# Segment maxima merged with carry rows picked by a TensorE product, the right layer product made a stage earlier, and batch-norm sums taken group by group

**Trace summary.** One profiled execution on the slowest core, in us unless ns is written; L12 is line 12 of the kernel. 1 busy time (PEld: TensorE's weight loads), 2 busy tenths in 40 slices (PEclk: granted clock), 3 DMA queues, 4 the chain that ended last, 5 costly groups with the idle time before them and its releaser, 6 DMA issues. The chain is left out here.

```text
span 4644.8 us, 68383 instructions
## 1 busy us (share of the span) xinstructions
PE 3043.4 (66%) x14965; PEld 2162.0 (47%) x14966; DVE 2845.7 (61%) x4909; ACT 1423.9 (31%) x3833; POOL 2344.8 (50%) x2672
## 2 busy tenths in 40 slices
PE   4789999999994468996000000000758889999988
PEld 2345555555552255554000000000636569999976
DVE  5879999999983753226344444443234338888842
ACT  1523333333330032222000000000243138888841
POOL 1377777777753700000677777776710543333354
PEclk9989999999996758998555555555866999999999
DMA  4767777777764500001566666665403148788853
GB/s 126 253 184 221 225 221 221 225 221 222 224 194 146 158 20 0 0 0 48 174 208 209 207 206 210 208 207 187 119 20 149 66 137 238 237 237 237 237 159 104
DMA packets 542423, 774.29 MB, mean 167 GB/s; under 512 B 66644, under 2 KB 439661, under 8 KB 542363
## 3 DMA queue, kind: packets, MB, share of 16 engines
q1 hardware_dynamic: 437003, 472.20, 31.6%
q0 software_dynamic: 105360, 301.40, 22.3%
HBM read 486.33 MB, written 287.05 MB: 167 GB/s over the span
## 5 line engine op out<-in xcount | busy, mean ns | idle before, releaser
L829 POOL DMA_INDIRECT xl<-xl_tab,gather_index x832 | 836.2, 1005 | 300.4 <-issue 196.3
L1563 POOL DMA_INDIRECT mb<-xp_tab,max_gather_index x784 | 750.5, 957 | 240.5 <-issue 221.1
L1606 PE MATMUL ft<-ident,last_max 128*128 128x128 f32 x2 | 0.7, 432 | 1006.1 <-PEq L1532 1006.1
L799 PE MATMUL segment_sum<-xl,same 128*128 128x260 f32 x1664 | 479.6, 412 | 53.7 <-ACT state L861 41.9
L1606 PEld LDWEIGHTS ft<-ident,last_max 128*128 128x128 f32 x2 | 0.3, 202 | 1006.5 <-issue 1006.5
L768 PE MATMUL zp<-xl,ident 128*128 128x512 f32 x832 | 439.7, 610 | 18.2 <-DVE q L915 10.3
L2221 PE MATMUL eh<-xt,ew_split 128*128 128x256 f32 x2736 | 397.9, 281 | 8.3 <-DVE xt L2297 8.3
L2335 POOL CAST ew_split<-ew_raw 128x256 fp32r<-128x256 f32 x458 | 211.7, 463 | 374.3 <-DVE ew_split L2293 225.3
L2206 PE MATMUL ey<-ew_split,eh_split 128*128 128x256 f32 x2736 | 395.0, 280 | 0.2 <-DVE eh_split L2311 0.2
L771 PE MATMUL zp<-xr_hi,onehot 128*128 x832 | 385.0, 485 | 0.0
L1585 DVE SCALAR_TENSOR_TENSOR mb<-mb,keep 128x256 f32<-128x256 f32 x672 | 326.5, 486 | 90.2
(11 more groups left out here) (435 smaller groups left out, 6453.4 us busy)
## 6 DMA issues: line engine op xcount, KB each, us to landing
soft_tab<-state SPq DMA_DIRECT2D x208, 528.0 KB
max_tab<-mb SPq DMA_DIRECT2D x112, 896.0 KB
ew_raw<-in_L_ffn_W1p SPq DMA_DIRECT2D x228, 256.0 KB, 4.9
ew_raw<-in_L_ffn_W2p SPq DMA_DIRECT2D x114, 256.0 KB, 5.0
ew_raw<-in_L_ffn_W2p SPq DMA_DIRECT2D x57, 512.0 KB, 6.3
dlb<-dl_tab SPq DMA_DIRECT2D x104, 256.0 KB, 4.4
slot_x<-slot_zeros SPq DMA_DIRECT2D x19, 768.0 KB, 19.9
xs<-slot_x SPq DMA_DIRECT2D x57, 256.0 KB, 3.9
```

Of the source, the lines that this page charges most:

```text
L799: nc.tensor.matmul(ob[t % 2][:, 0:XW], same[:, t, :], xl[:, k, t, :], start=True, stop=True).then_inc(s_o, 1)
L829: pool.indirect_dma_start(xl[:, k, t, :], None, xl_tab, bass.IndirectOffsetOnAxis(ix[:, k, t:t + 1], 0)).then_inc(s_row[k][t // HS], 16)
L1563: pool.indirect_dma_start(mb[:, b, t, :], None, xp_tab, bass.IndirectOffsetOnAxis(ix[:, b, t:t + 1], 0)).then_inc(s_mrow[b], 16)
```

**Old kernel.**

| what | value |
|---|---|
| time, median of 3 runs | 4644.37 us (4642.67 to 4645.29) |
| the profiled execution, its own time | 4646.41 us |
| span of its profile | 4644.8 us |
| last instruction of the maximum stage on VectorE ends | 3219.04 us |
| first gather of the group stage is issued | 3236.56 us |
| last ReLU of the group stage ends | 3410.71 us |
| `bn_stats` | 3411.11 to 3427.21 us |
| granted TensorE clock, mean of the span | 0.813 |

**Computes.**

```python
x = _layernorm(x)
loops = jnp.arange(n); src = jnp.concatenate([edge_index[0], loops]); dst = jnp.concatenate([edge_index[1], loops])
xp = jax.nn.relu(x @ W_proj.T + b_proj)
agg = jax.ops.segment_max(xp[src], dst, num_segments=n)
out = jax.nn.relu(agg @ W_l.T + b_l + x @ W_r.T)
mean, var = jnp.mean(out, axis=0), jnp.var(out, axis=0)
out = (out - mean) * jax.lax.rsqrt(var + BN_EPS) * gamma + beta
```

**Modification.**

- The carry rows stay in SBUF (`mcrow`). A one-hot matrix per tile (`carry_onehot`, 49 tiles of 128x128) is made at the start of the maximum stage by TensorE and VectorE; in the group stage a product with it puts each node's carry row into PSUM. The table `max_carry`, its store and its 49 gathers go.
- The layer weights are loaded and turned in the maximum stage; there TensorE also makes the right product of XT with W_r in 14 pieces of 448 columns, and ScalarE writes it with the bias over XT.
- The carry block and the group block become one, written without loops. The gathers have three group buffers and read their indices where they lie. Per group VectorE takes one wide maximum with the own rows and seven with PSUM; the left product is made in two halves of 448 columns, VectorE adds it to XT, and ScalarE applies the ReLU in place.
- `bn_stats` runs one group behind, in the group stage.

```diff
...
+        comb = ExitStack()
+        wt = sb("wlr_t", [P, 2, KF, F], c=comb)
+        bl = sb("bl", [P, KF], c=comb)
+        hot = sb("carry_onehot", [P, NT, P], c=comb)
+        SC = 250
+        NSC = N // SC
+        assert N % SC == 0
+        bn6 = sb("bn6", [P, KF, NSC, 6], c=comb)
...
+            quads = [slice(t, min(t + HB, NT)) for t in range(0, NT, HB)]
...
+            @block.tensor
+            def _(pe):
+                pe.wait_ge(s_mrf, 1)
+                for n, w in enumerate(quads):
+                    if n >= 2:
+                        pe.wait_ge(s_hot, n - 1)
+                    for t in range(w.start, w.stop):
+                        m = nc.tensor.matmul(cb[n % 2][:, t - w.start, :], mrf[:, t:t + 1].broadcast_to([P, P]), ident[:, :],
+                                             start=True, stop=True)
+                    m.then_inc(s_mrb, 1)
...
+                pe.wait_ge(s_lwt, 2)
+                for n in range(NHG):
+                    if n >= 2:
+                        pe.wait_ge(s_rx, n - 1)
+                    for o in range(KF):
+                        for k in range(KF):
+                            m = nc.tensor.matmul(rb[n % 2][:, o, 0:GW], wt[:, 1, k, o * P:(o + 1) * P],
+                                                 XT[:, k, n * GW:(n + 1) * GW], start=(k == 0), stop=(k == KF - 1))
+                    m.then_inc(s_rp, 1)
...
+                for n in range(NHG):
+                    act.wait_ge(s_rp, n + 1)
+                    for o in range(KF):
+                        m = nc.scalar.activation(XT[:, o, n * GW:(n + 1) * GW], rb[n % 2][:, o, 0:GW], ACT.Identity,
+                                                 bias=bl[:, o:o + 1])
+                    m.then_inc(s_rx, 1)
...
+                nc.vector.tensor_copy(mrf[:, :], max_run[:, :]).then_inc(s_mrf, 1)
+                for n, w in enumerate(quads):
+                    dve.wait_ge(s_mrb, n + 1)
+                    nc.vector.tensor_scalar(hot[:, w, :], cb[n % 2][:, 0:w.stop - w.start, :], node[:, 0:1], None,
+                                            ALU.is_equal).then_inc(s_hot, 1)
+                dve.wait_ge(s_hot, len(quads))
...
+        NM = 3
...
+            @block.gpsimd
+            def _(pool):
+                for t in range(NT):
+                    g, j = t // TU, t % TU
+                    if g >= NM and j == 0:
+                        pool.wait_ge(s_at, (g - NM + 1) * TU)
+                        alone(pool)
+                    pool.indirect_dma_start(ge[:, g % NM, j, :], None, max_tab,
+                                            bass.IndirectOffsetOnAxis(max_end[:, t:t + 1], 0)).then_inc(s_sg[g % NM], 16)
...
+                def carry(t):
+                    if t >= 2:
+                        pe.wait_ge(s_ag, t - 1)
+                    nc.tensor.matmul(cp[t % 2][:, 0:F], hot[:, t, :], crow[:, :], start=True, stop=True).then_inc(s_cp, 1)
+                def turn(t):
+                    pe.wait_ge(s_ag, t + 1)
+                    if t >= 2:
+                        pe.wait_ge(s_as, t - 1)
+                    for k in range(KF):
+                        m = nc.tensor.transpose(tb[t % 2][:, k * P:(k + 1) * P], ge[:, t // TU % NM, t % TU, k * P:(k + 1) * P],
+                                                ident[:, :])
+                    m.then_inc(s_at, 1)
+                def products(g):
+                    pe.wait_ge(s_as, (g + 1) * TU)
+                    for n in range(2):
+                        if g:
+                            pe.wait_ge(s_la, 2 * g - 1 + n)
+                        for o in range(KF):
+                            for k in range(KF):
+                                m = nc.tensor.matmul(ob[n][:, o, 0:GW], wt[:, 0, k, o * P:(o + 1) * P],
+                                                     agt[:, g % 2, k, n * GW:(n + 1) * GW], start=(k == 0), stop=(k == KF - 1))
+                        m.then_inc(s_lp, 1)
+                carry(0)
+                for t in range(NT):
+                    if t + 1 < NT:
+                        carry(t + 1)
+                    turn(t)
+                    if t % TU == 1 and t > TU:
+                        products(t // TU - 1)
+                products(NG - 1)
...
+            @block.scalar
+            def _(act):
+                def relu(g):
+                    for n in range(2):
+                        cols = slice((2 * g + n) * GW, (2 * g + n + 1) * GW)
+                        act.wait_ge(s_la, 2 * g + n + 1)
+                        nc.scalar.activation(XT[:, :, cols], XT[:, :, cols], ACT.Relu).then_inc(s_lo, 1)
+                for t in range(NT):
+                    g, j = t // TU, t % TU
+                    act.wait_ge(s_at, t + 1)
+                    if g >= 2 and j == 0:
+                        act.wait_ge(s_lp, 2 * (g - 1))
+                    nc.scalar.activation(agt[:, g % 2, :, j * P:(j + 1) * P], tb[t % 2][:, 0:F].rearrange("p (k n) -> p k n", k=KF),
+                                         ACT.Copy).then_inc(s_as, 1)
+                    if g and j == 4:
+                        relu(g - 1)
+                relu(NG - 1)
...
+                def add(g):
+                    for n in range(2):
+                        cols = slice((2 * g + n) * GW, (2 * g + n + 1) * GW)
+                        dve.wait_ge(s_lp, 2 * g + n + 1)
+                        nc.vector.tensor_tensor(XT[:, :, cols], XT[:, :, cols], ob[n][:, :, 0:GW], ALU.add).then_inc(s_la, 1)
+                chunks = lambda g: (g + 1) * TU * P // SC
+                def stats(g):
+                    dve.wait_ge(s_lo, 2 * g + 2)
+                    for n in range(chunks(g - 1), min(chunks(g), NSC)):
+                        for k in range(KF):
+                            v(nc.vector.bn_stats(bn6[:, k, n, :], XT[:, k, n * SC:(n + 1) * SC]))
+                for t in range(NT):
+                    g, j = t // TU, t % TU
+                    b = g % NM
+                    if j == 0:
+                        dve.wait_ge(s_ow[g % 2], 16 * (g // 2 + 1))
+                        dve.wait_ge(s_sg[b], 16 * TU * (g // NM + 1))
+                        nc.vector.tensor_tensor(ge[:, b], ge[:, b], ox[:, g % 2], ALU.max).then_inc(s_om, 1)
+                        dve.wait_ge(s_om, g + 1)
+                    dve.wait_ge(s_cp, t + 1)
+                    nc.vector.tensor_tensor(ge[:, b, j, :], ge[:, b, j, :], cp[t % 2][:, 0:F], ALU.max).then_inc(s_ag, 1)
+                    if g and j == 3:
+                        add(g - 1)
+                    if g and j == TU - 1:
+                        stats(g - 1)
+                add(NG - 1)
+                stats(NG - 1)
...
-                    for j in range(TU):
-                        for buf, ix, tab in ((ge, ie, max_tab), (gc, ic, max_carry)):
-                            pool.indirect_dma_start(buf[:, b, j, :], None, tab,
-                                                    bass.IndirectOffsetOnAxis(ix[:, b, j:j + 1], 0)).then_inc(s_sg[b], 16)
...
-                    v(nc.vector.tensor_tensor(ge[:, b], ge[:, b], gc[:, b], ALU.max))
-                    v.wait()
-                    nc.vector.tensor_tensor(ge[:, b], ge[:, b], ox[:, b], ALU.max).then_inc(s_ag, 1)
...
-                        for o in range(KF):
-                            m = nc.tensor.transpose(tb[s][:, (k * KF + o) * P:(k * KF + o + 1) * P],
-                                                    wn[:, s, o, k * P:(k + 1) * P], ident[:, :])
-                m.then_inc(s_w2, 1)
-                pe.wait_ge(s_w2, 3)
-
-                pe.sem_inc(s_fr, 2)
-                prime(pe, s_at, s_lp)
-                def trip(g, b):
-                    pe.wait_ge(s_ag, g + 1)
-                    def turn(j):
-                        q = j % 2
-                        done(pe, s_as, g * TU + j - 1 if j >= 2 else g * TU)
-                        for k in range(KF):
-                            m = nc.tensor.transpose(tb[q][:, k * P:(k + 1) * P], ge[:, b, j, k * P:(k + 1) * P], ident[:, :])
-                        m.then_inc(s_at, 1)
-                    turn(0)
-                    for j in range(TU):
-                        t, q = g * TU + j, j % 2
-                        if j + 1 < TU:
-                            turn(j + 1)
-                        done(pe, s_as, t + 1)
-                        done(pe, s_lo, t - 1 if j >= 2 else g * TU)
-                        for o in range(KF):
-                            for k in range(KF):
-                                nc.tensor.matmul(ob[q][:, o * P:(o + 1) * P], wt[:, 0, k, o * P:(o + 1) * P], ags[:, q, k, :],
-                                                 start=(k == 0), stop=False)
-                            for k in range(KF):
-                                m = nc.tensor.matmul(ob[q][:, o * P:(o + 1) * P], wt[:, 1, k, o * P:(o + 1) * P],
-                                                     XT[:, k, bass.ds(t * P, P)], start=False, stop=(k == KF - 1))
```

(172 more changed lines are left out.)

**Outcome.** The edit saved 1.0% of the run time.

The changed kernel takes 4597.64 us (median of 4 runs, 4593.61 to 4598.62) against 4643.52 us for the kernel before on the same chip. The ratio is 0.990 (95% interval 0.9883 to 0.9917): faster by 1%, some 46 us. The profiled execution took 4597.34 us, with a span of 4595.4 us.

A forecast was written before the change was run, and what follows sets the result against it. GpSimd's 98 gathers bound the group stage before, TensorE and VectorE after; sums end near 3376 instead of 3427 us, 51 us earlier, less 4 us charged for one-hot matrices: 4644 - 51 + 4 = 4597 us, range 4577 to 4622.

The forecast's parts named there:

- The main cause: Group stage: 98 gathers issued one after another on GpSimd, about 1.25 us each, make the path; half of them go.
- what a group took beyond GpSimd's 18.7 us: Group stage before: 18.7 us of gathers and index copies plus what the buffers hold up, so groups came every 22 us.
- The first group: Start of group stage: GpSimd starts near 3223.5 us, seven gathers 8.8 us, landing about 3: complete at 3235, not 3256.6 us.
- The new pace: Group stage: TensorE and VectorE set it; 17 us per group at full clock, 20 with part at half; tail 12 us.
- The right product is nearly free in the maximum stage: Maximum stage: TensorE and ScalarE were idle there, so the right product was called free.
- removed from the path: ... most of the sums: End of group stage: most of the batch-norm sums, 16.1 us standing alone at the end, leave the path.
- The one-hot matrices: Maximum stage: 49 small products at half clock, some 20 us, delay VectorE's first chunk some 8 us; 4 us charged.
- The strongest way to the other side: Group stage: TensorE at half clock throughout, groups 27 us, tail 18, sums end at 3427, time 4655 us; slower given 0.04.

**Why the time was right and one of its steps was wrong.**

The forecast was 4597 us and the median 4597.64 us. That agreement is partly luck, so here are the terms. Four kernels separate the gathers from the rest of the change; the last column is the stretch from the last copy of the maximum stage to the end of the sums, in one profile each.

| kernel | time, us | stretch, us |
|---|---|---|
| before, 98 gathers | 4643.5 | 208.2 |
| before, carry gathers left out | 4594.2 | 156.2 |
| changed, with a second gather per tile | 4612.0 | 173.7 |
| changed, 49 gathers | 4597.6 | 155.1 |

**The main cause holds: half of the gathers is gone.** The forecast said that the 98 gathers that GpSimd issues, one every 1.25 us, set the pace of 22 us per group. With its 49 carry gathers alone taken out, and their rows left out of the result, the kernel before took 4594.2 us, 50 us less, and its groups came every 15.4 instead of 22.0 us. That is the whole gain of the change. With a second gather per tile put back into the changed kernel the later groups kept 20.2 us, so gathers no longer set its pace.

What the gathers are worth depends on the rest, which the forecast did not separate. In the stretch of the table their removal gains 52.0 us in the kernel before and 18.6 us in the changed one. The rest of the change gains 34.5 us while 98 gathers are issued and 1.1 us once there are 49: it brings the first group 12.4 us forward, and makes the time from the first wide maximum to the end of the sums 11.3 us longer (139.9 against 128.6 us). Which part of the rest lets 98 gathers fit into a pace of 20.2 us (three group buffers, no index copies, or the sums in the groups) no run separates.

The forecast put what a group took beyond GpSimd's 18.7 us down to the buffers. From the first to the last group GpSimd waited only 7.6 us for them in the kernel before, 1.3 us per group; about 2.2 us per group were gather issues and index copies that took 1.65 to 2.80 us, where most issues took 0.95 and most copies 0.2.

**The first group** was forecast 21.6 us earlier (3235 instead of 3256.6 us). From the last copy of the maximum stage it came 22.4 us earlier. In that are 10.0 us that the kernel before gains when its carry gathers go (37.6 to 27.6 us), and 12.4 us from the store, the weight loads and the turns that no longer stand ahead of it: the first gather was issued 4.9 instead of 17.3 us after that copy.

**The new pace** was forecast at 9 us for the first group, 20 us for each of six, and 12 us of tail. Measured: 9.7 us, six groups in 119.6 us, 10.5 us. The reasoning, some 17 us at full clock and more with a part at half, holds in kind: at a granted clock of 1.00 and with the sums out of the way a group took 14.2 us, and the sums with the wait for the ReLU add 3.6 us, 17.7 in all. But the working gave that number by luck. Its terms (6.3 us of left products, 6 to 7 of carry products and turns, 2.3 of sums, 2.02 of wide maximum, 1.5 of additions) add up to 18.1 to 19.1 us, not 17. The carry products and turns took about 5 us of a group on TensorE at full clock, not 6 to 7, and the wait of 1.24 us for the ReLU was no term.

**The right product is nearly free in the maximum stage**, as forecast: TensorE made it in 42.4 us while GpSimd gathered, and that stage took 996.9 instead of 995.6 us. Four profiles with it there have the stage at 994.2 to 996.9 us, the one with it moved into the groups has it at 992.9 us, so a cost of 1 to 4 us is not excluded. Put back into the group stage it made the kernel 37 us slower, 4635.05 us, with groups of 25.7 us, longer than the 22.0 us of before. So the carry products, the split maxima and the sums that came into the groups would have used up nearly all of the gathers' gain (9 us of it were left); moving the right product out made room for them.

**The step that failed is "removed from the path: ... most of the sums".** They were moved to another place on it. The kernel before spent 16.1 us on them at the end; the changed kernel keeps 2.7 us there, but each of its steady groups takes 6.1 us more than one without sums (20.3 against 14.2 us). The sum did count VectorE's 2.3 us per group and allowed for a part at half clock, which is why the total survived. But it never weighed the two places against each other, and they do not balance: with all sums back at the end the changed kernel took 4577.6 us, 20 us less, and 121.6 instead of 139.9 us from the first wide maximum to the last sum. Of the 6.1 us, 2.3 are the sums themselves, then come 1.24 us of waiting for the ReLU, 1.6 us or somewhat more on the layer products (7.82 against 6.18 us) and about 0.7 us on a carry product that VectorE awaits (1.30 against 0.63 us), both at the lower clock. With the same sums moved to where VectorE waits for TensorE anyway the kernel took 4562.3 us, 35 us less than the change as it was made.

**The one-hot matrices** were forecast to take 20 us at half clock, to delay VectorE by 8 us and to cost 4 us in the end. TensorE was at 0.89 there, they took 15 us, VectorE's first chunk came 2.9 us later, counted from the first gather, and no cost is to be seen: five profiles with the matrices, of the changed kernel and four variants of it, have this stage at 992.9 to 996.9 us, and two without them at 995.6 and 996.3 us. The 4 us of this charge were nearly matched by 3.3 us by which unchanged code ahead of the stage ended later in that profile, which is chance.

**The strongest way to the other side**, TensorE at half clock throughout, did not come: the clock over five groups was 0.86. Its own terms (a group of 9 us, six of 27 and a tail of 18 from 3235 us on) end at 3424 us, which with the charge of 4 us is a time of some 4645 us, not 4655.

**What to carry to other kernels.**

When the pace of a stage is set by the issue of many small transfers, count the issues, and first see what the stage costs with half of them; here that experiment alone gave as much as the whole change. Take the parts of a change out one at a time as well: the same 49 gathers were worth 52 us before the rest was done and 19 after it. Work that is "hidden in a loop" is hidden only if it stands where its engine would wait: against sums at the end, the same `bn_stats` made the stage 18 us longer when put at the boundary where TensorE waited for VectorE, and 9 us shorter when put where VectorE waited for TensorE. A wait that is imposed on TensorE is dearer than its length, since the products after it can run at the lower clock.

**What the runs showed of the hardware.**

The clock of TensorE followed its waits. In the changed kernel, with 5.4 us of idle time once in a group, the granted clock of a stretch with that wait and its aftermath (3286 to 3300 us) was 0.76. With the right product put back into the groups, four product instructions of 448 columns took 3.19 us (1.2 GHz) after the same wait, against 1.67 us a few microseconds later (2.4 GHz). With all sums at the end and idle times of 1.5 us the clock stayed at 1.00 over six groups. The length of one wait does not decide it alone: in the kernel before, four product instructions of 128 columns took 1.22 us after an idle time of 2.41 us, and 0.71 us after one of 2.23 us. The Trainium skill, page "TensorE: Matmul & The Clock Gate", section "What's actually happening", names the same two levels and says that the idle array is throttled and activity releases it; the traces agree.

A gather's issue on GpSimd took 0.95 us, but one that began while VectorE's wide maximum of two SBUF tiles ran took 1.90 to 2.84 us in the changed kernel. Its timeline of GpSimd:

```profile
3265.46 0.94 POOL L1694 DMA_INDIRECT mge<-max_tab,max_end  x1 [0.30 <-issue]
3266.70 2.10 POOL L1694 DMA_INDIRECT mge<-max_tab,max_end  x1 [0.31 <-issue]
```

The wide maximum runs from 3265.98 to 3267.99 us: the issue that began ahead of it kept 0.94 us, the one that began in it took 2.10. The Trainium skill, page "GPSIMD Engine Reference", section "8. Key points", says that GpSimd shares its SBUF interfaces with VectorE and contends with instructions that have two SBUF inputs; the trace agrees for the wide maxima, with about one lengthened issue per maximum. In the maximum stage, beside VectorE's 0.5 to 0.6 us instructions that also have two SBUF inputs, none of 784 issues took over 1.21 us. In the changed kernel the cost is small, since GpSimd is ahead; in the kernel before, where GpSimd set the pace, ten lengthened issues added 10.8 us in seven groups.
